# Row normalizations of two attention stages: from VectorE's subtract-and-multiply to affine activations on ScalarE

**Profile.** One profiled execution on the slowest core, in us unless ns is written; L12 is line 12 of the kernel. 1 busy time (PEld: TensorE's weight loads), 2 busy tenths in 40 slices (PEclk: granted clock), 3 DMA queues, 4 the chain that ended last, 5 costly groups with the idle time before them and its releaser, 6 DMA issues.

```text
span 3573.5 us, 86637 instructions
## 1 busy us (share of the span) xinstructions
PE 2256.8 (63%) x25233; PEld 1725.1 (48%) x25233; DVE 2621.2 (73%) x18238; ACT 1449.2 (41%) x4282; POOL 1704.6 (48%) x4040
## 2 busy tenths in 40 slices
PE   9996777588676455553566555665566565566654
PEld 3443665478565344442444444444444444444443
DVE  0004999555111498885999999999999999999997
ACT  0001212131111233342655555555555555555554
POOL 0001444233588555553555555555555555555554
PEclk9998888697788655565555555555555555555555
DMA  8771222221233111010000000000000000000000
GB/s 326 292 293 46 67 69 69 69 67 55 51 69 74 28 32 31 27 31 24 8 7 7 7 7 7 7 7 7 8 7 7 7 7 7 7 7 7 7 8 7
DMA packets 164121, 166.69 MB, mean 47 GB/s; under 512 B 42981, under 2 KB 148759, under 8 KB 159961
## 3 DMA queue, kind: packets, MB, share of 16 engines
q1 hardware_dynamic: 146745, 147.99, 12.5%
q0 software_dynamic: 17312, 17.92, 2.5%
HBM read 130.64 MB, written 35.18 MB: 46 GB/s over the span
## 4 chain that ended last, share of the span: by engine, by line
POOL 16%; ACT 13%; PE 12%; DVE 6%; issue 5%; POOLq 1%; DMA 0%; SPq 0%; DVEq 0%; ACTq 0%
PE pr_ps L1461 6%; ACT pr_apart L1608 5%; POOL pr_gblk L1400 3%; ACT pr_oh_lo L1611 3%; ACT pr_q L1561 3%; PE pr_ps L1492 2%; PE pr_ps L1453 2%; POOL pr_fis L1344 2%; POOL pr_wgs L1344 2%; ACT pr_qT L1567 1%; POOL pr_fis L1354 1%; POOL pr_wgs L1362 1%; ACT pr_s L1577 1%; DVE pr_si L1709 1%; DVE pr_sw L1711 1%
## 5 line engine op out<-in xcount | busy, mean ns | idle before, releaser
L1492 PE MATMUL pr_ps<-pr_w_hi,pr_oh_lo 128*32 128x8 f16 x16640 | 269.0, 205 | 253.7 <-ACT pr_oh_lo L1611 233.7
L1492 PEld LDWEIGHTS pr_ps<-pr_w_hi,pr_oh_lo 128*32 128x32 f16 x16640 | 264.5, 158 | 268.2 <-issue 248.2
L1323 POOL TENSOR_TENSOR pr_nln<-pr_nrm 128x16 f32<-128x16 f32 x65 | 13.9, 214 | 635.0 <-ACT pr_nrm L1541 635.0
L1453 PE MATMUL pr_ps<-pr_ident,pr_q 128*128 128x128 f32 x260 | 72.2, 433 | 334.6 <-ACT pr_q L1561 334.6
L1461 PE MATMUL pr_ps<-pr_kblk,pr_qT 128*128 128x256 f32 x520 | 243.1, 647 | 56.4 <-ACT pr_qT L1567 56.4
L143 PE MATMUL em_ps<-em_x,em_w 128*128 128x512 f32 x576 | 254.6, 601 | 7.3 <-DMA em_x<-in_x_main 7.3
L1461 PEld LDWEIGHTS pr_ps<-pr_kblk,pr_qT 128*128 128x128 f32 x520 | 163.0, 329 | 118.1 <-ACT pr_qT L1567 82.5
L1453 PEld LDWEIGHTS pr_ps<-pr_ident,pr_q 128*128 128x128 f32 x260 | 46.5, 217 | 358.8 <-issue 332.2
L1766 DVE TENSOR_SCALAR pr_oh_lo<-pr_lo 128x256 f16<-128x256 uint16 x1560 | 218.7, 218 | 0.0
L1608 ACT ACTIVATE pr_apart<-pr_lo,pr_minus 128x256 f16<-128x256 uint16 x520 | 213.9, 502 | 0.0
L1709 DVE FIND_INDEX8 pr_si<-pr_sv,pr_s 128x8 uint32<-128x64 f32 x1040 | 203.5, 219 | 0.0
(11 more groups left out here) (321 smaller groups left out, 7365.2 us busy)
## 6 DMA issues: line engine op xcount, KB each, us to landing
em_x<-in_x_main SPq DMA_DIRECT2D x16, 2560.0 KB, 13.5
em_x<-in_x_main SPq DMA_DIRECT2D x16, 1536.0 KB, 7.0
mx_w_e<-in_w_ffn SPq DMA_DIRECT2D x16, 578.0 KB, 3.9
a_x<-h SPq DMA_DIRECT2D x64, 130.0 KB
a_xr<-h SPq DMA_DIRECT2D x64, 130.0 KB
h<-a_h SPq DMA_DIRECT2D x64, 130.0 KB
em_x<-in_x_main SPq DMA_DIRECT2D x16, 512.0 KB, 3.8
h<-em_tok POOLq DMA_DIRECT2D x16, 260.0 KB, 10.0
```

The lines of the kernel that those rows point to most:

```text
L1453: last = nc.tensor.transpose(ps_qT[:, j * P:(j + 1) * P], q[:, j * P:(j + 1) * P], ident[:, :])
L1492: last = nc.tensor.matmul(ps_w[g * 32:(g + 1) * 32, u * HI * SPLIT:(u + 1) * HI * SPLIT], oh_lo[:, :, c], w_hi[:, :, :, c].rearrange("p a ...
```

**Starting point.**

| | value |
|---|---|
| profiled execution, its own time | 3575.14 us |
| its span | 3573.5 us |
| busy: VectorE / ScalarE / GpSimd / TensorE | 2621.2 / 1449.2 / 1704.6 / 2256.8 us |
| first attention, one step: xf L461, four | 1.14 us |
| lm and le L422, L423 | 0.21, 0.22 us |
| h L436; from its start to that of raw L443 | 0.68; 1.92 us |
| raw L443; wei (mask) L292 | 0.39; 0.69 us |
| power L185, alone | 1.01 us |
| transposes of xf L348; copy L386; gate products L352 | 0.46; 0.39; 0.65 us |
| second attention, one step: y L681, four | 1.11 us |
| end of A L675 to the end of u's copy L623 | 1300.76 to 1304.47 us |
| exponentials L602, L604, from the first to the next instruction | 1308.14 to 1310.64 us |
| from the end of these to the end of A | 2.94 us from the reciprocal's start |
| xb L538, on GpSimd | 1.28 us |

**Reference program.**

```python
def _layernorm(x, axis=-1, eps=1e-05):
    m = jnp.mean(x, axis=axis, keepdims=True)
    v = jnp.var(x, axis=axis, keepdims=True)
    return (x - m) / jnp.sqrt(v + eps)
...
h = _L0_tok_ref(x, ...)
h = h + _L0_attn_ref(_layernorm(h, axis=-1), ...)   # rotary keys and queries, softplus(tril(k q)) @ v @ Wp + bp
h = h + _L0_ffn_ref(_layernorm(h, axis=-1), ...)    # 16 experts, gated by softmax(xf @ gate_w)
h = h + _L1_attn_ref(_layernorm(h, axis=-1), ...)   # three banded softmaxes, then a normalization of its own
h = h + _L1_ffn_ref(_layernorm(h, axis=-1), ...)    # product keys, top 16 of each
```

**Change tried.**

`power_rsqrt` becomes `scale_and_shift`: beside the root r = (v + eps)^-0.5 GpSimd makes 0 - m and multiplies it by r. The four subtract-and-multiply loops leave VectorE's programs; ScalarE does each as `Identity(r * x + shift)`, one activation per image. In ScalarE's program xn of tile i+2 stands at the head of step i in both attentions; xf of tile i stands ahead of the copy of its transposes; y of tile i-1 stands behind xn, at the head of step i, a step later than it stood on VectorE.

```diff
-def power_rsqrt(nc, pool, steps, var_ready, n, y, t, v, mhalf, eps, done):
+def scale_and_shift(nc, pool, steps, var_ready, n, rstd, shift, t, mv, mhalf, eps, zero, done):
     pool.wait_ge(var_ready, n + 1)
-    st = Steps(pool, steps, n)
-    st.link(nc.gpsimd.tensor_tensor(t, v, eps, ALU.add))
-    nc.gpsimd.tensor_tensor(y, t, mhalf, ALU.pow).then_inc(done, 1)
+    st = Steps(pool, steps, 3 * n)
+    st.mark(nc.gpsimd.tensor_tensor(shift, zero, mv[:, :, 0], ALU.subtract))
+    st.link(nc.gpsimd.tensor_tensor(t, mv[:, :, 1], eps, ALU.add))
+    st.link(nc.gpsimd.tensor_tensor(rstd, t, mhalf, ALU.pow))
+    nc.gpsimd.tensor_tensor(shift, shift, rstd, ALU.mult).then_inc(done, 1)
...
 # attend0, ScalarE's step
+                    if has(i, 2):
+                        a.wait_ge(s["rstd1"], i + 3)
+                        after(a, s["x_T"], i + 2)
+                        for g in range(GB):
+                            last = nc.scalar.activation(xn[:, g, :], x[:, g, :], ACT.Identity, bias=shift1[:, g:g + 1], scale=rstd1[:, g:g + 1])
+                        last.then_inc(s["normed"], 1)
...
                     if has(i, 0):
+                        a.wait_ge(s["rstd2"], i + 1)
+                        after(a, s["xf_T"], i)
+                        after(a, s["xf_stored"], 16 * i)
+                        for g in range(GB):
+                            last = nc.scalar.activation(xf[:, g, :], h[:, g, :], ACT.Identity, bias=shift2[:, g:g + 1], scale=rstd2[:, g:g + 1])
+                        last.then_inc(s["xf_ready"], 1)
                         a.wait_ge(s["xf_T"], i + 1)
...
 # attend0, VectorE's step: the loops of L426-430 and L456-462 go; ahead of h one more wait
                         after(v, s["h_stored"], 16 * i)
+                        after(v, s["xf_ready"], i)
...
 # attend1, ScalarE's step; the loops of L636-641 and L678-682 on VectorE go
                     if has(i, 2):
+                        a.wait_ge(s["rstd1"], i + 3)
+                        after(a, s["x_T"], i + 2)
+                        after(a, s["xb_ready"], i + 2)
+                        for g in range(GB):
+                            last = nc.scalar.activation(xn[:, g, :], x[:, g, :], ACT.Identity, bias=shift1[:, g:g + 1], scale=rstd1[:, g:g + 1])
+                        last.then_inc(s["normed"], 1)
+                    if has(i, -1):
+                        a.wait_ge(s["rstd2"], i)
+                        after(a, s["h_ready"], i - 1)
+                        for g in range(GB):
+                            last = nc.scalar.activation(y[:, g, :], res[:, g, :], ACT.Identity, bias=shift2[:, g:g + 1], scale=rstd2[:, g:g + 1])
+                        last.then_inc(s["y_ready"], 1)
+                    if has(i, 2):
                         a.wait_ge(s["x_T"], i + 3)
```

More of the change, by code:

```diff
@@ L217, in attend0 @@
         x = sb("x", [T, GB, D]); xr = sb("xr", [T, GB, D]); xn = sb("xn", [T, GB, D])
-        stats1 = sb("stats1", [T, GB, 6]); mv1 = sb("mv1", [T, GB, 2]); ln1 = sb("ln1", [T, GB]); rstd1 = sb("rstd1", [T, GB])
-        stats2 = sb("stats2", [T, GB, 6]); mv2 = sb("mv2", [T, GB, 2]); ln2 = sb("ln2", [T, GB]); rstd2 = sb("rstd2", [T, GB])
-        gate1 = sb("gate1", [T, 1]); gate2 = sb("gate2", [T, 1]); mhalf = sb("mhalf", [T, GB]); eps = sb("eps", [T, GB])
+        stats1 = sb("stats1", [T, GB, 6]); mv1 = sb("mv1", [T, GB, 2]); ln1 = sb("ln1", [T, GB]); rstd1 = sb("rstd1", [T, GB]); shift1 = sb("shift1", [T, GB])
+        stats2 = sb("stats2", [T, GB, 6]); mv2 = sb("mv2", [T, GB, 2]); ln2 = sb("ln2", [T, GB]); rstd2 = sb("rstd2", [T, GB]); shift2 = sb("shift2", [T, GB])
+        gate1 = sb("gate1", [T, 1]); gate2 = sb("gate2", [T, 1]); mhalf = sb("mhalf", [T, GB]); eps = sb("eps", [T, GB]); zero = sb("zero", [T, GB])
         xT = sb("xT", [D, W])
@@ L282, in _ @@
                 nc.gpsimd.memset(eps[:, :], EPS)
+                nc.gpsimd.memset(zero[:, :], 0.0)
                 nc.gpsimd.memset(mhalf[:, :], -0.5).then_inc(s["ready"], 1)
@@ L293, in body @@
                     if has(i, 0):
-                        power_rsqrt(nc, pool, s["power2_step"], s["var2"], i, rstd2[:, :], ln2[:, :], mv2[:, :, 1], mhalf[:, :], eps[:, :], s["rstd2"])
+                        scale_and_shift(nc, pool, s["power2_step"], s["var2"], i, rstd2[:, :], shift2[:, :], ln2[:, :], mv2, mhalf[:, :], eps[:, :], zero[:, :], s["rstd2"])
                     if has(i, 3):
-                        power_rsqrt(nc, pool, s["power1_step"], s["var1"], i + 3, rstd1[:, :], ln1[:, :], mv1[:, :, 1], mhalf[:, :], eps[:, :], s["rstd1"])
+                        scale_and_shift(nc, pool, s["power1_step"], s["var1"], i + 3, rstd1[:, :], shift1[:, :], ln1[:, :], mv1, mhalf[:, :], eps[:, :], zero[:, :], s["rstd1"])
                     if has(i, 1):
@@ L424, in body @@
                                                 ALU.subtract).then_inc(s["l_sub"], 1)
[L425 to L430, removed]
                     if has(i, 0):
@@ L454, in body @@
                         row_stats(nc, v, s["stat1_step"], i + 3, gate1[:, :], x, stats1, mv1, s["var1"])
[L455 to L462, removed]
                 pipelined(v, body, STEPS, 3, 1)
@@ L634, in body @@
                 def body(i):
[L635 to L641, removed]
                     if has(i, 1):
@@ L676, in body @@
                         last.then_inc(s["A"], 1)
[L677 to L682, removed]
                 pipelined(v, body, STEPS, 3, 1)
```

**Effect.** Change in run time: -0.17%.

The changed kernel takes 3564.4 us (median of 12 runs), the kernel before, on the same chips, 3570.8: a ratio of 0.9983, 95% interval 0.9975 to 0.9992. Of the 83 us that were forecast 6.4 came.

The account below looks back on a forecast made before the run. VectorE set both attentions' steps; relieved, loops through in-order queues would bound them at 8.5 and 12.15 us. Over 32 steps each, gains of 48 and 35 us, together 83, the rest unchanged: 3489 us, range 3450 to 3535.

Parts of the forecast that it names:

- the forecast of 83 us: Both attentions: gains of 48 us in the first and 35 us in the second, together 83 us, giving 3489 us.
- 7.16 us a step: VectorE loses xn (1.11 us) and xf (1.14) in the first attention, xn (3.80) and y (1.11) in the second.
- GpSimd's two small operations: GpSimd, both attentions: two more small operations per root, 0.2 us each, judged by its eps add.
- The feared way to the slower side: GpSimd's two operations cost 1.01 us like the power, each root ends 1.6 us later, 3615 us; chance of slower 0.04.
- The ring that was summed for the first attention: First attention: loop through in-order queues, from the logits' maximum to gate products and handing over, 8.5 us a step.
- 8.5 us, a gain of 1.5 x 32 = 48 us: First attention: step falls from 10.02 us to 8.5 us, over 32 steps a gain of 48 us.
- 12.15 us, a gain of 1.1 x 32 = 35 us: Second attention: step falls from 13.27 us to 12.15 us, over 32 steps a gain of 35 us.
- The ring through ScalarE: Second attention: AT, products and u's copy 3.7, xn 1.25, y 1.25, xT 0.45, exponentials 2.5, A 3.0: 12.15 us.
- four 1.2 us: ScalarE: a 128-column activation about 0.30 us, between 243 ns for 64 columns and 420 for 260; four 1.2 us.

**Why the forecast of 83 us was wrong: two rings through ScalarE, and a clock that fell.**

The main cause: with VectorE relieved, a step of the first attention is set by a ring between TensorE and ScalarE, and in that ring TensorE's granted clock fell from 0.83 to 0.67 (means of 350 to 610 us), so that the step stayed at 10.1 us where 8.5 had been forecast. With small products that nobody reads put into TensorE's waits, and nothing else changed, the clock was 0.86, the step 9.36 us, and the kernel took 3538.6 us and not 3564.4. The stretch before and after (busy us of PE, PEld, DVE, ACT and POOL with counts, then the granted clock):

```profile
350.00:610.00 260.00, 185.35 (x1235) 154.29 (x1233) 245.52 (x1067) 55.09 (x155) 109.24 (x152) 0.83 0.26 68
...
350.00:610.00 260.00, 217.30 (x1221) 182.78 (x1222) 196.74 (x866) 133.21 (x360) 123.77 (x251) 0.67 0.26 69
```

**What was right.** VectorE lost 209.5 us of work (2621.2 less 2411.7) where the forecast took 7.16 us a step, 229 in all, and GpSimd's two small operations cost 0.2 us each: a root with its shift takes 1.71 us (508.34 to 510.05). The feared way to the slower side, GpSimd operations at the price of the power, did not come about. The ring that was summed for the first attention (maximum of the logits, statistics, mask, root, xf, its transposes, gate products: 8.5 us) exists: the step from 342.30 to 350.83 us has it, 8.53 us long, and TensorE waits for xf there. It is one step of 32.

**The step that failed for the first attention: "8.5 us, a gain of 1.5 x 32 = 48 us".** The sum took TensorE's pieces at the clock of the kernel before, and left out the ring that lies beside it: keys and queries, values, output, transposes of xf in TensorE's in-order queue, then the copy, xn, three functions of the softplus and the copy xT in ScalarE's. The timeline after, one turn from the end of one keys-and-queries to the end of the next (500.70 to 510.95 us):

```profile
499.63 1.07 PE L332 MATMUL a_ps<-a_xT,a_wkq 128*128 128x260 f32 x2
...
503.14 0.41 PE L351 MATMUL a_ps<-a_ident,a_xf 65*128 65x65 f32 x4
...
503.58 0.39 ACT L401 ACTIVATE a_xfTs<-a_ps 128x260 f32<-128x260 f32 x1 [2.02 <-PE a_ps L351]
503.97 1.65 ACT L373 ACTIVATE a_xn<-a_x,a_shift,a_rstd 65x128 f32<-65x128 f32 x4
...
505.52 0.36 ACT L378 ACTIVATE a_ab<-a_ps 65x260 f32<-65x260 f32 x1
...
506.70 0.36 ACT L386 ACTIVATE a_xT<-a_ps 128x260 f32<-128x260 f32 x1
...
507.12 3.83 PE L332 MATMUL a_ps<-a_xT,a_wkq 128*128 128x260 f32 x8 [0.78 <-ACT a_xT L386]
```

TensorE 2.85 us (500.70 to 503.55), ScalarE 3.48 (503.58 to 507.06), keys and queries 3.83, and 0.09 of handing over: 10.25 us. At the higher level keys and queries alone would be 2.02, as they were at 344.31. Of ScalarE's part xn holds little by its own length: beside it TensorE makes the gate products and the scores, which end at 505.28, and the first function of the softplus, which needs the scores, starts at 505.52. In this turn xf was ready at 501.57, long before TensorE came to it: the price of xf was not on the path.

What TensorE did around the fall of its clock, in slices of 1 us of the kernel after (busy us of PE, then the granted clock; 0.50 is 1.2 GHz, 1.00 is 2.4 GHz):

```profile
503.00:504.00 1.00, 0.55 (x7) 1.00 0.20 50
504.00:505.00 1.00, 0.97 (x14) 1.00 0.02 6
505.00:506.00 1.00, 0.61 (x8) 0.87 0.38 127
506.00:507.00 1.00, 0.34 (x4) 0.50 0.12 36
507.00:508.00 1.00, 0.88 (x2) 0.50 0.64 189
```

Before the fall it waited 0.48 us for the copy of xf's transposes and 0.39 for xn, after it 0.78 for xT, all three ScalarE's, and the costliest products of the step followed at 1.2 GHz. The small products of the run above stood ahead of these three waits. The Trainium skill ("TensorE: Matmul & The Clock Gate", Part 1) says that the clock is gated down by default and that activity of the engine releases it; the traces here agree, as filling those waits brought the mean clock from 0.67 to 0.86. The kernel before had waits too, and lower clocks at times (0.75 from 370 to 390 us), but VectorE was the longest there, busy 245.5 of the 260 us, and the step stayed at 10.0 us. Why its waits cost less clock than those of the changed kernel is not shown.

That ScalarE's price itself, whatever the clock, kept the step long is refuted by the run with the small products: its activations cost 481 ns as in the change, and the step was 9.36 us. A second run agrees. With one activation for four images (0.81 us for 1.65; three of the four are left without their own root and shift) the kernel took 3524 to 3531 us in the executions in which the clock was held (0.88 in the stage of the profiled one), but 3551 to 3566 in those whose clock, as a mean over the whole execution, was near the change's (0.641 to 0.649; the change has 0.640 to 0.645). So the price acts mainly through the waits that it makes for TensorE. Why the clock was held in six of nine executions and not in the others stays open.

**The step that failed for the second attention: "12.15 us, a gain of 1.1 x 32 = 35 us".** The step measured 12.89 us, and the stage gave some 6 us. The ring through ScalarE (from A's end through the products behind it, xn, y, xT and the exponentials to A) is the one that was summed, but one wait of it was missed and one term was too small. The wait: y is now made on ScalarE behind xn of the next step, and VectorE's next res, which overwrites what y reads, waits for it (160.2 us in the stage). The statistics behind res come late on VectorE, and A begins 0.5 us after the last exponential:

```profile
1306.39 1.64 ACT L607 ACTIVATE a_y<-a_res,a_shift,a_rstd 65x128 f32<-65x128 f32 x4
...
1308.16 0.69 DVE L665 TENSOR_TENSOR a_res<-a_ps,a_xb 65x512 f32<-65x512 f32 x1 [4.68 <-ACT a_y L607]
...
1310.59 0.21 ACT L620 ACTIVATION_READ_ACCUMULATOR a_ex<-a_near,a_m 65x1 f32 x1
...
1311.29 0.17 DVE L675 RECIPROCAL a_es<-a_es 65x8 f32<-65x8 f32 x1
```

With y made of a tile that res does not overwrite (it then lacks the output part of res), A followed the exponentials at once, the step fell from 12.89 to 12.35 us and the kernel took 3551.4 us; 0.45 us of the 0.54 are this wait, the rest the clock. The term: "four 1.2 us" was read between two activations that have neither a scale nor a bias per row. The ones of the change have both and take 481 ns each, four of them 1.54 us from one normalization's start to the next instruction (1304.85 to 1306.39), so that xn and y cost 0.6 us a step more than summed. The Trainium skill ("ScalarE: Activation LUTs", What ACT_TABLE_LOAD costs) gives 186 ns and 0.833 per column, and some 93 for each such operand: by that an estimate of 479 ns for 128 columns, beside the 481 measured. The other way round, the products behind A took 1.97 us, as the sum had them, where the granted clock was 0.50, and 1.08 where it was 1.00: steps with the former last 13.11 to 13.37 us, those with the latter 12.23.

**What to carry to other kernels.**

When the engine that sets a step is relieved, write down every ring that is left, engine by engine in queue order, with the clock-dependent pieces at both levels of TensorE's clock: here the step was 8.53 us at the higher level, set by one ring, and 10.25 at the lower, set by another and as long as the step before. Work moved onto an engine that TensorE waits for can cost twice, as a term of the ring and through the clock, which fell here from 0.83 to 0.67. And look at what the moved instruction reads: whoever overwrites it next now waits for the new engine.

**What the runs showed of the hardware that was not expected.**

- 88.3 us of TensorE products that nobody reads made the kernel 26 us faster; with half as many again, 12 us of that were lost.
- On VectorE the slow neighbour of GpSimd's wide operations moved rather than went. Before, xn took 948 ns apiece in the second attention beside them (338 in the first) and A 501; after, xn is gone and A takes 302, but the products of ex, which now run while xb does, went from 246 to 468 ns. In the run with y made of a tile that res does not overwrite, they are back at 246, and A is at 521.
